# Fused patch embedding, attention and mixture of experts: the last group's routing a unit forward, its rows stored by GpSimd, and qkv weight loads behind the row moves

**Trace summary.** One profiled execution on the slowest core, in us unless ns is written; L12 is line 12 of the kernel. 1 busy time (PEld: TensorE's weight loads), 2 busy tenths in 40 slices (PEclk: granted clock), 3 DMA queues, 4 the chain that ended last, 5 costly groups with the idle time before them and its releaser, 6 DMA issues.

```text
span 679.9 us, 16684 instructions
## 1 busy us (share of the span) xinstructions
PE 656.5 (97%) x6464; PEld 624.4 (92%) x6464; DVE 503.0 (74%) x1160; ACT 311.5 (46%) x686; POOL 249.3 (37%) x332
## 2 busy tenths in 40 slices
PE   8899999999999999999999988999999999999994
PEld 6788899999998999999999988999999999999994
DVE  6968877988987888888896985775757484757561
ACT  4564445545445454454554464543525252625330
POOL 8864010220401203102023346563545545354513
PEclk9899999999999999999999999999999999999998
DMA  8841000000000000000000322645344334343202
GB/s 276 260 102 34 1 2 19 8 16 16 19 19 1 20 19 20 18 2 19 19 18 16 108 66 53 182 119 136 97 90 115 80 103 96 100 93 93 31 9 23
DMA packets 33550, 42.83 MB, mean 63 GB/s; under 512 B 7607, under 2 KB 27097, under 8 KB 33487
## 3 DMA queue, kind: packets, MB, share of 16 engines
q1 hardware_dynamic: 20031, 27.72, 13.0%
q0 software_dynamic: 11280, 11.59, 9.6%
q10 hardware_dynamic: 2176, 2.64, 1.3%
HBM read 32.77 MB, written 10.25 MB: 63 GB/s over the span
## 4 chain that ended last, share of the span: by engine, by line
PE 69%; DVE 16%; issue 4%; DMA 3%; SPq 3%; POOL 2%; ACT 2%; POOLq 0%; DVEq 0%
PE pair L1735 11%; PE pair L1736 11%; PE pair L1737 11%; PE lone L1735 7%; PE lone L1737 6%; PE lone L1736 6%; PE pair L1849 4%; PE ct_ps L1859 4%; PE vt_ps L1836 3%; SPq L501 2%; PE lone L2064 2%; DVE vals L1271 2%; DVE zsum L1261 2%; DVE top L1252 2%; DVE expo L1255 2%
## 5 line engine op out<-in xcount | busy, mean ns | idle before, releaser
L898 POOL DMA_INDIRECT out<-yrow,held x48 | 75.1, 1566 | 98.2 <-DVE yrow L1687 89.9
L1135 ACT ACTIVATE act_f<-pair 128x384 f32<-128x384 f32 (+1 forms) x120 | 48.7, 455 | 73.8 <-PE pair L1737 73.8
L1735 PE MATMUL pair<-xe_hi,fc_hi 128*128 128x384 f32 (+1 forms) x256 | 82.0, 320 | 0.0
L1736 PE MATMUL pair<-xe_lo,fc_hi 128*128 128x384 f32 (+1 forms) x256 | 81.7, 319 | 0.0
L1737 PE MATMUL pair<-xe_hi,fc_lo 128*128 128x384 f32 (+1 forms) x256 | 81.6, 319 | 0.0
L968 ACT ACTIVATE expo<-expo 69x552 f32<-69x552 f32 x64 | 42.5, 664 | 59.2 <-DVE expo L1255 58.5
L954 ACT ACTIVATE qkv<-pair,bq_sb 128x276 f32<-128x276 f32 x97 | 47.2, 486 | 33.0 <-PE pair L1737 32.6
L954 ACT ACTIVATE qkv<-lone,bq_sb 128x276 f32<-128x276 f32 x95 | 46.1, 485 | 33.6 <-PE lone L1737 33.4
L879 POOL DMA_INDIRECT held<-token_rows,found_ix x45 | 53.4, 1186 | 21.7 <-issue 12.4
L1735 PE MATMUL pair<-xT_hi,wq_hi 128*128 128x276 f32 x194 | 59.8, 308 | 0.0
L1735 PE MATMUL lone<-xT_hi,wq_hi 128*128 128x276 f32 x190 | 58.5, 308 | 0.4 <-DVE z_row L1197 0.4
(11 more groups left out here) (298 smaller groups left out, 1986.8 us busy)
## 6 DMA issues: line engine op xcount, KB each, us to landing
raw_fc<-c_fc SPq DMA_DIRECT2D x8, 1024.0 KB, 5.8
raw_pj<-c_proj SPq DMA_DIRECT2D x8, 1024.0 KB, 6.2
raw<-w_qkv SPq DMA_DIRECT2D x6, 512.0 KB, 10.5
out<-h SPq DMA_DIRECT2D x8, 276.0 KB
token_rows<-sent POOLq DMA_DIRECT2D x7, 285.7 KB, 7.2
raw<-patches SPq DMA_DIRECT2D x3, 384.0 KB, 4.8
raw<-patches ACTq DMA_DIRECT2D x3, 384.0 KB, 7.3
raw<-w_l ACTq DMA_DIRECT2D x1, 1024.0 KB, 7.6
```

The source lines that it names most:

```text
L898: pool.indirect_dma_start(out, bass.IndirectOffsetOnAxis(ap=xg[p][0:n, t, D:D + 1].bitcast(U32), axis=0), yrow[p][0:n, t, :], None, bounds ...
L1135: gelu = act.activation(act_f[f % 2][:, a:b], pair[f % 2][:, h, 0:b - a], ACT.Gelu)
L1735: pe.matmul(dst, l_hi, r_hi, start=(first and n == 0), stop=False)
L1736: pe.matmul(dst, l_hi, r_lo, start=False, stop=False)
```

**Starting point.**

| | before |
|---|---|
| median of the runs | 678.59 us |
| profiled execution | 681.78 us, span 679.9 us |
| TensorE busy (of the span) | 656.5 us (97%) |
| VectorE busy | 503.0 us (74%) |
| ScalarE busy | 311.5 us (46%) |
| GpSimd busy | 249.3 us (37%) |
| granted TensorE clock, mean | 0.992 of full speed |
| DMA | 42.83 MB, mean 63 GB/s |

**Task.**

```python
# x [32,3,96,96] -> 36 patches of 768 per picture; txt [32,32,256]
z = layernorm(patches, g1, b1) @ W_proj + b_proj        # [32,36,256]
z = layernorm(z, g2, b2)
h = concat([cls, z], 1) + pos_emb
h = concat([h, txt], 1)                                 # [32,69,256], 2208 tokens
n = layernorm(h)
q, k, v = (n @ w + b for w, b in qkv)                   # 16 heads of 64
s = einsum('bhqp,bhkp->bhqk', q, k) / 8
attn = softmax(s, axis=2)                               # over the queries
h = h + einsum('bhqk,bhkp->bqhp', attn, v).reshape(...) @ l_w.T + l_b
n = layernorm(h)
logits = n @ w_g                                        # 8 experts, top 2
rank = cumsum(one_hot(top_2), over tokens)              # capacity 690 rows of an expert
xe = rows of n for each expert                          # [8,690,256]
y = gelu(xe @ c_fc[e]) @ c_proj[e]                      # 256 -> 1024 -> 256
out = h + (routing weights) * y, added back to the tokens' rows
```

**Modification.** In the last group, what is worked for group 6 comes a unit earlier on every engine, with the order of the PSUM banks changed to match; VectorE's table and early indices (`add_table`, `find_soon`) go from unit 7 to unit 5, and in unit 7 `weigh_values` comes ahead of `low_ctx`. Expert 0's weights are loaded two units sooner and their splits start in the last two units. Behind the last unit, 29 `spare` matmuls and the waits among them go; the early tiles are turned between the last projections, and the first expert blocks come right after the gate's logits (four before `count`, six before `tabulate`). The flags of the last tiles (`tiles_last`) are made by VectorE. All rows of `token_rows` are stored in one layout with three whole rows in a stretch per partition, and the last group's by one GpSimd DMA, where SyncE had two. In the patch stage the loads of weight pieces 3 to 5 come behind moves of rows, the late text loads ahead of the moves of block 4, and the splits of the weights on ScalarE, VectorE and GpSimd come later; `root_rows` comes ahead of `root_patches`.

```diff
@@ -57,7 +57,9 @@
 NQKV = 3 * PAIRS
 UNITS = 2 * BPG
 BANKS = 4
-EARLY = 4
+EARLY = 6
+COUNTED = 4
+AHEAD, MIDST = 2, 5
 LEAD = 2
 RING = 4
 EACH = 2 * BPG
...
@@ -525,20 +532,20 @@
                 b, n, r, t, m = run
                 sp.dma_start(every[r:r + m, t, groups, :], txt_seq[b, n:n + m, groups, :]).then_inc(done, 16)
 
-            load_wq(3)
             for run in TEXT_RUNS:
                 load_text(run, slice(0, 1), s_text)
-            load_wq(4)
             move_rows(0)
-            load_wq(5)
             move_rows(1)
             load_text(TEXT_RUNS[0], slice(1, GROUPS), s_texts)
             load_text(TEXT_RUNS[1], slice(1, GROUPS), s_texts)
             move_rows(2)
+            load_wq(3)
             move_rows(3)
-            move_rows(4)
             for run in TEXT_RUNS[2:]:
                 load_text(run, slice(1, GROUPS), s_texts)
+            move_rows(4)
+            load_wq(4)
+            load_wq(5)
             for i in range(5, PT - 1):
...
@@ -562,18 +569,11 @@
             def load_pj(e):
                 sp.dma_start(raw_pj[:, :, :], c_proj[e].rearrange("o (k p) n -> p (o k) n", p=128)).then_inc(s_pjl, 16)
 
-            bank, n = USE[("qkv", ALL - 1, 2)]
+            bank, n = USE[("qkv", ALL - 3, 1)]
             sp.wait_ge(s_full[bank], n)
             load_fc(slice(0, 1))
             load_pj(slice(0, 1))
 
-            t = slice((GROUPS - 1) * TPG, TILES)
-            x2_tile = x2_dram.rearrange("(t p) d -> p t d", p=TR)
-            sp.wait_ge(s_ids, GROUPS)
-            sp.wait_ge(s_x2, GROUPS)
-            sp.dma_start(x2_tile[:, t, 0:D + 1], sent[:, :, 0:D + 1]).then_inc(s_last, 16)
-            sp.wait_ge(s_prob, 6 * (GROUPS - 1) + 3)
-            sp.dma_start(x2_tile[:, t, D + 1:], sent[:, :, D + 1:]).then_inc(s_last, 16)
             store_h(GROUPS - 1)
 
...
@@ -694,16 +692,16 @@
             root_patches(1)
             pool.wait_ge(s_small, 16)
             for i in range(PT):
+                root_rows(i)
                 if i + 2 < PT:
                     root_patches(i + 2)
-                root_rows(i)
                 if i >= 2 and i % 2 == 0:
                     scale_odd(i - 1)
-                if i in (1, 3):
-                    low_wq(i // 2)
-                if i == 2:
+                if i == 0:
                     pool.wait_ge(s_pos, 16 * (len(POS_RUNS) + len(SHIFT_RUNS)))
                     pool.tensor_tensor(pos_sb[:, :, :], pos_sb[:, :, :], pos_in[:, :, :], ALU.add).then_inc(s_summed, 1)
+                if i in (6, 7):
+                    low_wq(i - 6)
                 if i == 4:
                     pool.wait_ge(s_summed, 1)
                     pool.wait_ge(s_class, 16 * BPG)
@@ -756,7 +754,7 @@
                 wait(pool, s_ids, st, lambda i: i + shift + 1)
                 wait_apart(pool, s_x2, st, lambda i: i + shift + 1)
                 g = st.of(lambda i: i + shift)
-                pool.dma_start(x2_tile[:, bass.ds(g * TPG, TPG), :], sent[:, :, :]).then_inc(s_sent, 16)
+                pool.dma_start(x2_dram[g * GT:(g + 1) * GT, :].rearrange("(p t) d -> p t d", p=TR), sent[:, :, :]).then_inc(s_sent, 16)
 
             def spread(st, shift):
...
@@ -785,6 +783,18 @@
                                    tile_id[:, :, :, :].rearrange("p c n s -> p c (n s)").unsqueeze(2)
                                    .broadcast_to([TR, TPG * TOPK, NEXP, PARTS * XT]), ALU.mult).then_inc(s_spread, 1)
 
+            def spread_last():
+
+                last = GROUPS - 1
+                bank, nth = USE[("table", last - 1, 0)]
+                pool.wait_ge(s_free[bank], nth)
+                pool.wait_ge(s_spread, SPREAD * last + 3)
+                pool.tensor_tensor(in_spot[:, :, :, :],
+                                   chosen[:, :, :, :].rearrange("p t k e -> p (t k) e").unsqueeze(3)
+                                   .broadcast_to([TR, TPG * TOPK, NEXP, PARTS * XT]),
+                                   tile_id[:, :, :, :].rearrange("p c n s -> p c (n s)").unsqueeze(2)
+                                   .broadcast_to([TR, TPG * TOPK, NEXP, PARTS * XT]), ALU.mult).then_inc(s_spread, 1)
+
...
@@ -866,7 +876,11 @@
             fetch_soon()
             root_last()
             weigh_last()
-            spread(Step(GROUPS), -1)
+            pool.wait_ge(s_prob, 6 * (GROUPS - 1) + 3)
+            pool.wait_ge(s_ids, GROUPS)
+            pool.wait_ge(s_x2, GROUPS)
+            pool.dma_start(x2_dram[TOKENS - GT:, :].rearrange("(p t) d -> p t d", p=TR), sent[:, :, :]).then_inc(s_last, 16)
+            spread_last()
...
@@ -1007,18 +1021,14 @@
                     load_patch(i + PBUF)
                 if i < NOW:
                     high_wq(i)
-                if NOW < i <= 6:
-                    high_wq(i - 1)
+                if i == 5:
+                    high_wq(3)
                 if i == 5:
                     act.dma_start(bq_sb[:, :], b_qkv).then_inc(s_const, 16)
                     act.dma_start(bl_sb[:, :], b_l).then_inc(s_const, 16)
                     act.dma_start(wg_sb[:, :, :], w_g.rearrange("(k p) n -> p k n", p=128)).then_inc(s_const, 16)
-                if i == 4:
+                if i == 6:
                     act.dma_start(wl_raw, w_l.rearrange("(k p) n -> p k n", p=128)).then_inc(s_wll, 16)
-                if i >= PT - 2:
-                    act.wait_ge(s_wll, 16)
-                    w = slice((i - PT + 2) * 4, (i - PT + 3) * 4)
-                    act.activation(wl_hi[:, w, :], wl_raw[:, w, :], ACT.Copy).then_inc(s_wl_hi, 1)
 
             act.wait_ge(s_const, 48)
             for m in range(LEAD):
...
                     put_qkv(m + LEAD, 0)
                     put_qkv(m + LEAD, 1)
+                if m == ALL - 2:
+                    for q in range(4):
+                        split_fc(Step(0), 0, q)
                 if m + 1 < ALL:
                     put_exp(Step(g), u)
                 if m + LEAD < ALL:
                     put_qkv(m + LEAD, 2)
-                if g >= 1 and g + 1 < GROUPS and u == 6:
+                if m == 0:
+                    high_wq(5)
+                if m in (1, 2):
+                    high_wl(m - 1)
+                if g >= 1 and more and u == 6:
                     put_gap(Step(g), -1)
-                if m == ALL - 2:
-                    for q in range(4):
-                        split_fc(Step(0), 0, q)
-
             for m in range(ALL):
                 unit(m)
+            act.activation(warm[:, :], plus_half[:, :], ACT.Gelu)
+            split_pj(Step(0), 0)
             put_ctx(Step(GROUPS - 1), UNITS - 1)
-            split_pj(Step(0), 0)
             split_pj(Step(0), 1)
             put_y(Step(GROUPS), -1)
+            put_first(0, 0)
+            put_first(0, 1)
             split_pj(Step(0), 2)
             split_pj(Step(0), 3)
...
@@ -1116,15 +1141,17 @@
                 act.wait_ge(s_half_gelu, f + 1)
                 act.activation(act_hi[:, f, 0:KEPT], act_e[f % STAGED][:, :], ACT.Copy).then_inc(s_half_hi, 1)
 
+            first_gelu(0)
+            first_gelu(1)
             act.wait_ge(s_h2, GROUPS)
             act.wait_ge(s_fall, 2)
             scale_last(0)
-            put_first(0)
             scale_last(1)
             scale_last(2).then_inc(s_x2, 1)
-            for f in range(KF):
+            for f in range(2, KF):
                 first_gelu(f)
-            put_first(1)
+            put_first(1, 0)
+            put_first(1, 1)
 
             def stage_d(st):
...
@@ -1435,6 +1462,21 @@
                 dve.tensor_tensor(in_row[:, :, :], row_no[:, :].unsqueeze(2).broadcast_to([TR, TPG * TOPK, XR]),
                                   spot[:, :].unsqueeze(1).broadcast_to([TR, TPG * TOPK, XR]), ALU.is_equal).then_inc(s_in_row, 1)
                 wait(dve, s_free[bank], st, nth)
+
+            def tiles_last():
+
+                last = GROUPS - 1
+                t = slice(last * TPG, TILES)
+                dve.wait_ge(s_reach, GROUPS)
+                dve.wait_ge(s_parts, 16)
+                dve.tensor_tensor(in_tile[:, :, :], reached[:, :, 0:XT], reached[:, :, 1:XT + 1], ALU.subtract)\
+                    .then_inc(s_spread, 1)
+                dve.wait_ge(s_spread, SPREAD * last + 1)
+                for n in range(PARTS):
+                    dve.tensor_tensor(tile_id[:, :, n, :].rearrange("p (t k) s -> p t k s", k=TOPK),
+                                      in_tile[:, :, :].rearrange("p (t k) s -> p t k s", k=TOPK),
+                                      parts_of[:, t, n:n + 1].unsqueeze(3).broadcast_to([TR, TPG, TOPK, XT]), ALU.mult)\
+                        .then_inc(s_spread, 1)
 
             def add_table(st, shift):
...
@@ -1543,8 +1585,8 @@
                     low_patches(i + 1)
                 if i + 2 < PT:
                     norm_patches(i + 2)
-                if 1 <= i <= NOW:
-                    low_wq(i - 1)
+                if i == 3:
+                    low_wq(0)
                 if i == PT - 1:
```

(145 more changed lines are left out.)

**After the run.** Run time went up by 1.5%.

| | before | after |
|---|---|---|
| median of the runs | 678.78 us (677.46 to 682.66) | 691.29 us (689.98 to 692.7) |
| ratio after to before | | 1.0152, 95% interval 1.0111 to 1.0193 |
| profiled execution, span | 681.78 us, 679.9 us | 689.98 us, 688.2 us |
| granted TensorE clock, mean | 0.992 | 0.983 |
| VectorE's first and last `expo` of attention | 50.9 and 391.1 us | 63.3 and 404.6 us |

The profiled execution of before lies at the upper end of its kernel's runs (in all comparisons they went from 677.15 to 684.04 us), and the one of after is the lowest of its four.

A forecast was written before the change was run, and what follows sets the result against it. TensorE was taken to bound attention and the experts, with the change acting elsewhere: 3.5 us at the handover plus 2.5 us in the patch stage, 6 us off 678.6, gave 672.6; it predicted 672.5 us, range 667 to 677.5.

The forecast's parts named there:

- later weight pieces have slack until their units: Patch stage: loading later weight pieces later was taken to cost nothing, within a patch-stage gain of 2.5 us.
- the units start 2 to 3 us earlier: Patch stage: reordered GpSimd work, splits taken off VectorE and ScalarE, and earlier text loads; called 2.5 us of gain.
- a shorter wait of ScalarE for GpSimd's `z_nm`: Patch stage: ScalarE waited 6.9 us for GpSimd's z_nm; reordered GpSimd work should help start the units earlier.
- The handover: From the last group to expert 0: a gain of 3.5 us, with TensorE left waiting about 4 us.
- the gather of expert 0's late tiles hung on the last store: Handover: store took 6.47 us; rows ready about 1.5 us earlier, one DMA landing perhaps 1.5 to 2 us quicker.
- 3.20 us of issue: Handover: GpSimd's issue time in the first gather, which the prediction left as it is.
- TensorE reach the late tiles 5.5 us sooner: Handover: waits and spare matmuls removed; TensorE already waited 2.48 us there, so only the late gather's gain counts.
- The waits for `vals` (1.25 us) and for the early tiles (0.73 us): Handover: TensorE's waits; vals now come ahead of low_ctx, and the early tiles' gather should have landed long before.
- the spare matmuls, worth 4 us: Handover: ten spare matmuls took 1.44 us, so removing 29 was put at about 4 us of TensorE time.
- Moving group 6's routing a unit forward: Last group of attention: removes no work and should cost or bring nothing.
- The prediction's own way to a slower kernel: VectorE delays TensorE about a microsecond in four units, late weight pieces stall group 0, gather unmoved: 681 us; slower, chance 0.05.

**Why the prediction was wrong.**

It forecast 672.5 us, 6 us faster; the change made the kernel 12.5 us slower, 691.3 us.

**The main cause is the order of the transfers in the patch stage.** With only that order put back (weight pieces 3 to 5 among the patch loads, the moves of block 4 ahead of the late texts, `w_l` two blocks sooner), the changed kernel took 680.8 us instead of 691.3 us. With the whole old patch stage it took 676.7 us. So of 14.6 us lost there, 10.5 us lie with the transfers and 4.1 us with what is left, the engines' order of work. The engines' order was not put back alone.

**The step that failed: "later weight pieces have slack until their units", and the units start 2 to 3 us earlier.** By VectorE's first `expo` of attention (50.9 and 63.3 us) the units started 12.4 us later. The pieces have slack where their low parts are used, but ScalarE's split of piece 3 stood at patch block 5 of an engine that works in order. The piece was issued at 35.61 us behind three blocks' moves; ScalarE waited 6.6 us, and TensorE 5.34 us behind it. Moving that split alone to block 8 gave 3.7 us.

The other half of this loss was not looked at in the prediction at all: the rows are moved out of a ring of four buffers (`z_row`), so the `z_row` of block 8 waits for block 4's moves. These were issued some 5.5 us later than before (45.4 instead of about 40 us), behind text loads, and the last of them landed 7.97 us after its issue. TensorE waited 4.95 us. Moving them ahead of the texts alone gave 7.4 us; both edits gave 9.7 us. In the old order the weight pieces and `w_l` had landed by about 38 us, and block 4's moves went out behind them: the DMA engines moved 253 GB/s over 34 to 38 us and 39 GB/s over the next 4 us. In the new one these loads shared the queue and the DMA engines with the moves, and which `z_row` waited only changed with the order. By the Trainium skill, page "DMA: Bandwidth & Descriptors", section "Queues, rings and completion order", the queues of SyncE and ScalarE are rings on the same 16 DMA engines, and an engine takes the descriptors of a ring in order. The trace agrees in kind: the last of block 4's moves, which are 6 to 36 KB each, landed 7.97 us after its issue, while `w_l` (1 MB, from ScalarE's queue) and two weight pieces of 512 KB (from SyncE's, issued right behind it) were under way and the DMA engines moved up to 410 GB/s. How the 7.97 us divide between these loads wasn't tried.

**The clock added to it.** After the wait of 5.34 us the granted clock was 0.50 over 42 to 46 us, the lower of its two levels, where it had been 1.00 in the same stretch before. The prediction had no such term. What the clock cost by itself is not separated from the waits.

**GpSimd's order was taken for a gain and cost time.** The prediction counted on a shorter wait of ScalarE for GpSimd's `z_nm`, 6.9 us before. It was 3.2 us in the changed kernel, but there ScalarE was held up elsewhere: with the old transfers and GpSimd's new order it was 9.2 us. The statistics that TensorE transposes come from the same in-order engine and now stand behind the row work and behind an add that waits for moves. With the old transfers and the new order TensorE waited 3.70 us for them in one place, at a granted clock of 0.81 over 42 to 46 us after it. This is the largest wait in the 4.1 us that remained; how the 4.1 us divide between GpSimd's order, the later splits and the clock wasn't tried.

**The handover gained, but 1.8 us and not 3.5 us.** With the old patch stage the change took 676.7 us, against 678.4 us. The prediction was right that the gather of expert 0's late tiles hung on the last store (3.98 us of wait before; in the changed kernel it waits for its indices). With SyncE's two DMAs back in place of GpSimd's one, the kernel with the old patch stage took 680.4 us, 3.7 us more. In the traces 2.5 us of this lie in the handover, where TensorE waited 2.56 us for the late tiles. The rest comes ahead of the handover, where the two kernels are alike and the one with SyncE's DMAs had a granted clock of 0.88 and 0.69 over 60 to 68 us. Of the 2.5 us only part is the store itself. The first late gather started 1.6 us later after the last `expo` (23.0 instead of 21.4 us), and it took 3.27 us instead of 1.39 us. This gather took 5.14 us before, and the prediction had left its 3.20 us of issue as they were.

It was wrong on TensorE. It had TensorE reach the late tiles 5.5 us sooner and wait about 4 us for them. There was no wait; counted from the last `expo` of attention it reached them after 27.8 us instead of 29.6 us (420.6 us less 391.05 us before), 1.8 us sooner. The waits for `vals` (1.25 us) and for the early tiles (0.73 us) did go. But of the spare matmuls, worth 4 us, 2.1 us came back as waits of 0.67, 0.78 and 0.62 us for ScalarE's activations and VectorE's `in_row`: they had filled time that this chain needs. Another 0.7 us is work taken ahead of the late tiles, and about 0.9 us is not accounted for.

The base was also read from an execution at the upper end of its kernel's runs: it took 681.8 us, and the median was 678.6 us. Its wait of 2.48 us for the late tiles was followed by a granted clock of 0.51 over 423 to 426 us. From the last `expo` to the end the changed kernel is 5.2 us shorter in the profiles, where the medians leave 1.8 us to the handover; how long that wait and that gather are in a median execution of before, no trace shows.

**What held.** Moving group 6's routing a unit forward brought and cost nothing in attention, as forecast: from the first to the last `expo` of the last group it was 40.5 us before and 40.7 us after. The prediction's own way to a slower kernel (681 us, with VectorE holding TensorE up in four units and late weight pieces stalling the first group of attention) named the weight pieces, but the stall came ahead of attention, in the patch stage.

**What to carry to other kernels.**

When a load is moved later, follow three things beside its user: the engine that unpacks it in order and what stands behind it there, the small transfers it will share queue and DMA engines with, and the buffers that those free. In a stage like this one, where small moves release a ring of buffers, put bulk loads ahead of the moves, even if their data are needed much later; here that was worth 10.5 us. Filler matmuls are worth only what the chain behind them can deliver sooner; look at what ends last there before counting them as gain. Before a term is taken from a profile, see where that execution lies among the runs of its kernel.

**What the runs showed of the hardware.**

The last store of 286 KB landed 3.1 us after GpSimd issued it as one DMA, and took 7.10 us as SyncE's two DMAs (277 and 9 KB) with the same layout in DRAM, with SyncE's store of `h` (276 KB) right behind it. The windows show the difference in how many of the 16 DMA engines were busy. With GpSimd's store (old patch stage), SyncE's store of `h` alone at 403 us, then GpSimd's store at 407 us:

```profile
403.00:404.00 1.00, 1.00 (x8) 1.00 (x7) 0.86 (x5) 0.97 (x3) 0.81 (x3) 1.00 0.26 70
407.00:408.00 1.00, 1.00 (x6) 0.68 (x4) 1.00 (x1) 0.07 (x1) 0.89 (x1) 1.00 0.94 275
```

With SyncE's two DMAs and the store of `h` behind them:

```profile
408.00:412.00 4.00, 2.61 (x19) 2.15 (x18) 3.93 (x10) 1.75 (x5) 1.20 (x1) 1.00 0.23 63
412.00:416.00 4.00, 3.88 (x28) 3.60 (x27) 3.86 (x12) 2.81 (x6) 0.34 (x1) 1.00 0.28 75
```

SyncE's stores kept about a quarter of the DMA engines' time busy (0.23 to 0.28), whether one or two were under way, and GpSimd's 0.94. This suggests that both the way of issue and the neighbour bear on the 7.10 us; neither was tried alone.

The first gather of the late tiles took 1.39 us after GpSimd's store and 3.27 us after SyncE's, 5.14 us in the profile of before; no row shows what it did in that time beyond "issue".

A wait of TensorE of 2.48 us for the late tiles was followed by a granted clock of 0.51 over the next 3 us in the profile of before, and one of 2.56 us, with SyncE's DMAs in the changed kernel, by 1.00.

The kernel with GpSimd's store and the old patch stage ran within 676.4 and 677.8 us in ten runs, the kernel before between 677.3 and 683.6 us in the same comparison, and the one with SyncE's two DMAs and the old patch stage between 679.3 and 682.5 us.
